# Query products of both batches moved ahead of all key products

## The edit

The tokens of both batches and the query weights (now in four parts) are loaded first. Both batches' tokens are normalised together, turned and evicted ahead of any context row, and the four query groups run ahead of the context's turns and of all keys. The small constants come by a transfer of their own on ScalarE's queue. Two filler matmuls go. Key products and tokens take other banks, and ScalarE, VectorE and GpSimd follow the new order. `wq_h` moves into memory of `w_h1`; expert 1 is loaded when batch 1's context is turned and the queries are multiplied, as the old wait also asked.

```diff
-WARM = (13, 3)
+WARM = (11, 3)
...
-                return (bank[4:6] + bS + bank[6:8])[j % 6]
+                return (bS + bank[6:8] + bank[4:6] + bS)[j]
...
-            return bS[c][:, 0:L] if b == 0 else bT[c][:, S:SK]
+            return bS[c][:, b * L:(b + 1) * L]
...
+            def load_queries(f):
+                sp.dma_start(wq[:, f, :, :], Wq[f].rearrange("p (c n) -> p c n", c=C)
+                             ).then_inc(wq_in[f], 16)
+
+            for b in range(B):
+                load_x(b)
+            load_queries(0)
 
             for r in range(CT):
                 sp.dma_start(ctx_raw[0:SR - ODD, 0, r, :],
                              ctx_in[0, 0:CT * (SR - ODD), :].rearrange("(p r) d -> p r d", r=CT)
                              [:, r, :]).then_inc(ctx_row[r], 16)
-            load_x(0)
-            sp.dma_start(raw0[:, 0:LINE + C * PART], Wk_first).then_inc(wk_in[0], 16)
-            load_keys(1)
-            load_keys(2)
-            load_keys(3)
+            for f in range(1, KPARTS):
+                load_queries(f)
+            for part in range(KPARTS):
+                load_keys(part)
             load_ctx(1, 0, SR - ODD)
             load_ctx(1, SR - ODD, SR)
-            load_x(1)
-            sp.dma_start(wq[:, :, :], Wq).then_inc(wq_in, 16)
...
-            sp.wait_ge(kvt_done, C * B)
+            sp.wait_ge(ctx_turned, C * B)
             sp.wait_ge(qproj, PAIRS // 2)
...
+            def turn_latents(b):
+
+                pe.wait_ge(latents_done, b + 1)
+                for c in range(C):
+                    pe.transpose(turned_latents(b, c), rows[0:L, b, CT, c * P:(c + 1) * P],
+                                 ident[0:L, 0:L]).then_inc(latents_turned, 1)
+
+            def turn_context(b):
+
+                if b == 1:
+                    pe.wait_ge(q_lo_done, 2)
+                for r in range(CT):
+                    pe.wait_ge(context_done, CT * b + r + 1)
                     for c in range(C):
-                        to = turned_context(b, c) if r < CT else turned_latents(b, c)
-                        at = r * SR if r < CT else 0
-                        mm = pe.transpose(to[:, at:at + n], rows[0:n, b, r, c * P:(c + 1) * P],
-                                          ident[0:n, 0:n])
+                        mm = pe.transpose(turned_context(b, c)[:, r * SR:(r + 1) * SR],
+                                          rows[0:SR, b, r, c * P:(c + 1) * P],
+                                          ident[0:SR, 0:SR])
                         if r == CT - 1:
                             mm.then_inc(ctx_turned, 1)
...
+                if b == 0 and j in (2, 3):
+
+                    pe.wait_ge(val_dve if j == 2 else val_act, 1)
+                if b == 0 and j in (4, 5):
+
+                    pe.wait_ge(q_lo_done, j - 1)
...
             def project_q(f):
 
                 to = q_bank(f)
+
+                def products(w, rows_of, first, last):
+                    for i in range(2):
+                        for c in range(C):
+                            mm = pe.matmul(to[:, i * N:(i + 1) * N], w[:, f, c, i * P:(i + 1) * P],
+                                           rows_of[:, c, :, S:SK],
+                                           start=(first and i == 0 and c == 0),
+                                           stop=(last and i == 1 and c == C - 1))
+                    return mm
+
+                pe.wait_ge(wq_hi, f + 1)
+                if f == 0:
+                    pe.wait_ge(lat_hi_act, 1)
+                    pe.wait_ge(lat_hi_dve, 1)
+                products(wq_h, kv_h, True, False)
+                if f > 0:
+                    products(wq_h, kv_l, False, False)
                 pe.wait_ge(wq_lo, f + 1)
+                mm = products(wq_l, kv_h, False, f > 0)
                 if f == 0:
-
-                    pe.wait_ge(kv_hi_dve, 1 + C)
-                    pe.wait_ge(kv_lo_dve, B)
-                if f == 2:
-
-                    pe.wait_ge(k_lo_done, PAIRS)
-                for i in range(2):
-                    j = 2 * f + i
-                    for c in range(C):
-                        cols = slice(j * P, (j + 1) * P)
-                        mm = three(to[:, i * N:(i + 1) * N], wq_h[:, c, cols], wq_l[:, c, cols],
-                                   kv_h[:, c, :, S:SK], kv_l[:, c, :, S:SK], c == 0, c == C - 1)
+                    pe.wait_ge(lat_lo, 1)
+                    mm = products(wq_h, kv_l, False, True)
                 mm.then_inc(qproj, 1)
...
-            turn_rows(0)
+            for b in range(B):
+                turn_latents(b)
             keep_clock(WARM[1])
 
+            for f in range(PAIRS // 2):
+                project_q(f)
+            turn_context(0)
             for j in range(HP):
...
-                    turn_rows(1)
-            for n in range(KT):
-                project_v(0, n)
-            for f in range(PAIRS // 2):
-                project_q(f)
-            for n in range(KT, 2 * KT):
+                    turn_context(1)
+            for n in range(2 * KT):
...
+            act.dma_start(small, small_in).then_inc(small_loaded, 16)
...
+            act.wait_ge(x_aggr, B)
+            act.activation(ve[0:L, :, CT], mv[0:L, :, CT, 1], ACT.Sqrt,
+                           bias=eps[0:L, 1:2], scale=1 + EPS).then_inc(x_root, 1)
+            query_weights_hi(0)
+            act.wait_ge(small_loaded, 16)
+            latents_in(kv_h).then_inc(lat_hi_act, 1)
+            latents_in(val).then_inc(lat_val_act, 1)
+            query_weights_hi(1)
+            query_weights_hi(2)
             act.wait_ge(c_aggr, CT)
             act.activation(ve[:, 0, 0:CT], mv[:, 0, 0:CT, 1], ACT.Sqrt, bias=eps[0:SR, 0:1]
                            ).then_inc(c_root, 1)
-            act.wait_ge(x_aggr, 1)
-            act.activation(ve[0:L, 0, CT:CT + 1], mv[0:L, 0, CT, 1:2], ACT.Sqrt,
-                           bias=eps[0:L, 1:2], scale=1 + EPS).then_inc(x_root, 1)
+            query_weights_hi(3)
             key_weights_hi(0)
             values_in(kv_h, 0).then_inc(kv_hi_act, 1)
             key_weights_hi(1)
             values_in(val, 0).then_inc(val_act, 1)
-            key_weights_hi(2)
-            key_weights_hi(3)
+            for f in range(PAIRS // 2):
+                queries_hi(f)
+                if f > 1:
+                    key_weights_hi(f)
             for j in range(PAIRS):
                 keys_hi(0, j)
                 if j == 2:
@@ -915,19 +948,12 @@
                 if j == 3:
                     act.activation(unread[:, :], neghalf[:, 0:1], ACT.Exp)
                     act.activation(tgate[:, :], gates, ACT.Tanh).then_inc(tanh_done, 1)
-                if j in (5, 6):
-                    query_weights_hi(j - 5)
-            for n in range(KT):
+                if j == 5:
+                    value_weights_hi(1)
...
+            def latents_in(dst):
+
+                dve.wait_ge(latents_turned, C * B)
+                return dve.tensor_scalar(dst[:, 1, :, S:SK],
+                                         bS[1][:, 0:N].rearrange("p (b l) -> p b l", b=B),
+                                         lnw[:, 2, 1:2], lnw[:, 3, 1:2], ALU.mult, ALU.add)
+
+            def latents_lo():
+
+                dve.wait_ge(lat_val_act, 1)
+                dve.wait_ge(lat_val_dve, 1)
+                for c in range(C):
+                    i = dve.tensor_tensor(kv_l[:, c, :, S:KW], val[:, c, :, S:KW],
+                                          plain(kv_h[:, c, :, S:KW]), ALU.subtract)
+                i.then_inc(lat_lo, 1)
...
+            for b in range(B):
+                latent_stats(b)
+            for b in range(B):
+                latent_var(b)
+            latents_rstd()
+            for b in range(B):
+                latent_norm(b)
+            dve.wait_ge(small_loaded, 16)
+            latents_in(kv_h).then_inc(lat_hi_dve, 1)
+            latents_in(val).then_inc(lat_val_dve, 1)
+            latents_lo()
             for r in range(CT):
                 context_stats(0, r)
                 if r > 0:
                     context_var(0, r - 1)
             context_var(0, CT - 1)
-            latent_stats(0)
             first_context_rstd()
             for r in range(CT):
                 context_norm(0, r)
-                if r == 0:
-                    latent_var(0)
-            first_latent_rstd()
-            latent_norm(0)
 
             values_in(kv_h, 0).then_inc(kv_hi_dve, 1)
             values_in(val, 0).then_inc(val_dve, 1)
             values_lo(0, 1)
+            for f in range(PAIRS // 2):
+                queries_lo(f)
             for r in range(CT):
                 context_stats(1, r)
             for r in range(CT):
                 context_var(1, r)
             context_eps(1)
-            latent_stats(1)
-            latent_var(1)
-            latent_eps(1)
             for r in range(CT):
                 context_norm(1, r)
-            latent_norm(1)
             for j in range(PAIRS):
```

(94 more changed lines are left out.)

35 lines of the change are left out of this document (7 added, 28 removed).

## The program it belongs to

```python
ln = _layernorm(latents, ln2_w, ln2_b)          # latents = _layernorm(x)
xn = _layernorm(ctx, ln1_w, ln1_b)
q = ln @ Wq                                     # 256 -> 1024
k, v = split(concatenate([xn, ln], axis=-2) @ Wkv)
w = softmax((q * scale) @ (k * scale).T)
x = x + tanh(g_xattn) * ((w @ v) @ Wo)
x = x + tanh(g_ffn) * experts(layernorm(x))     # one shared, top 2 of 4 routed
```

## The kernel as it stood

| | |
|---|---|
| time, median of 3 runs | 174.98 us (174.53 to 175.33) |
| profiled execution: its time / its span | 174.69 us / 172.9 us |
| TensorE busy | 166.4 us (96%) |
| ScalarE / VectorE / GpSimd busy | 108.8 / 107.1 / 72.2 us |
| granted TensorE clock, all cores | 1.0 |
| first key product begins | 10.26 us |

### One profiled run, no edit

The page is one execution under the profiler, slowest core; times in us unless marked ns, Lnnn a source line. Parts: engine busy times, 40 slices in busy tenths (PEclk is TensorE's granted clock), DMA queues, the critical chain, the costliest instruction groups (busy, mean ns, idle before and its releaser), DMA issues.

```text
span 172.9 us, 3530 instructions; the slowest of 8 cores (171.8 to 172.9 us)
## 1 busy us (share of the span) xinstructions
PE 166.4 (96%) x1312; PEld 141.8 (82%) x1312; DVE 107.1 (62%) x260; ACT 108.8 (63%) x237; POOL 72.2 (42%) x90
## 2 busy tenths in 40 slices
PE   6799999999999999999999899999999999999993
PEld 6668879967777777778777578859999999999993
DVE  2599753532866653355485574535899898986553
ACT  3184988355987697876475564545876876743350
POOL 2087857802799869998364333058000000000000
PEclk9999999999999999999999999999999999999999
DMA  4999170077004910000000000089999000000001
GB/s 81 254 305 311 40 225 0 0 221 293 4 0 131 349 38 0 4 0 0 0 4 0 0 6 0 4 250 311 292 325 349 14 4 0 0 4 0 4 0 53
DMA packets 3969, 16.74 MB, mean 97 GB/s; under 512 B 582, under 2 KB 1390, under 8 KB 3184
## 3 DMA queue, kind: packets, MB, share of 16 engines
q1 hardware_dynamic: 3942, 16.50, 30.2%
q10 hardware_dynamic: 10, 0.02, 0.1%
HBM read 16.29 MB, written 0.23 MB: 96 GB/s over the span
## 4 chain that ended last, share of the span: by engine, by line
PE 89%; DMA 3%; DVE 3%; ACT 2%; issue 1%; SPq 0%; POOL 0%
PE bank L424 17%; PE bank L426 16%; PE bank L425 16%; PE bank L560 8%; PE bank L603 8%; PE bank L577 8%; PE bank L476 4%; PE bank L485 4%; PE bank L468 4%; DMA ctx_raw<-in_ctx 3%; PE bank L439 1%; PE bank L766 1%; PE bank L768 1%; SPq L376 0%; PE bank L718 0%
## 5 line engine op out<-in xcount | busy, mean ns | idle before, releaser
L1122 DVE TENSOR_REDUCE nmax<-bank 112x1 f32<-112x487 f32 x32 | 19.8, 659 | 20.0 <-PE bank L560 20.0
L1443 POOL TENSOR_SCALAR prob<-prob,rinv 112x487 f32<-112x487 f32 x32 | 21.6, 690 | 23.7 <-DVE rinv L1129 23.7
L857 ACT ACTIVATE prob<-bank,nmax 112x487 f32<-112x487 f32 x32 | 21.1, 663 | 12.3 <-DVE nmax L1122 12.3
L425 PE MATMUL bank<-xnT_h,w_l 128*128 128x224 f32 (+1 forms) x94 | 25.7, 274 | 0.0
L426 PE MATMUL bank<-xnT_l,w_h 128*128 128x224 f32 (+1 forms) x94 | 25.7, 273 | 0.0
L424 PE MATMUL bank<-xnT_h,w_h 128*128 128x224 f32 (+1 forms) x94 | 25.7, 273 | 0.0
L1478 POOL TENSOR_TENSOR w_l<-raw,w_h 128x360 fp32r<-128x360 f32 x24 | 22.3, 960 | 5.4 <-ACT w_h L885 5.4
L1002 ACT ACTIVATE sl<-bank 128x224 f32<-128x224 f32 (+1 forms) x26 | 9.3, 356 | 17.3 <-PE bank L426 17.1
L426 PEld LDWEIGHTS bank<-xnT_l,w_h 128*128 128x128 f32 (+1 forms) x94 | 17.9, 190 | 0.0
L424 PEld LDWEIGHTS bank<-xnT_h,w_h 128*128 128x128 f32 (+1 forms) x94 | 17.8, 189 | 0.0
L425 PEld LDWEIGHTS bank<-xnT_h,w_l 128*128 128x128 f32 (+1 forms) x94 | 17.8, 189 | 0.0
(11 more groups left out here) (150 smaller groups left out, 413.2 us busy)
## 6 DMA issues: line engine op xcount, KB each, us to landing
raw<-in_experts SPq DMA_DIRECT2D x5, 1392.0 KB, 9.4
raw<-in_experts SPq DMA_DIRECT2D x5, 768.0 KB, 10.9
wq<-in_wq SPq DMA_DIRECT2D x1, 1024.0 KB, 9.2
raw<-in_wv SPq DMA_DIRECT2D x2, 512.0 KB, 10.5
raw<-in_wo SPq DMA_DIRECT2D x2, 512.0 KB, 6.0
raw<-in_wk SPq DMA_DIRECT2D x3, 256.0 KB, 5.8
ctx_raw<-in_ctx SPq DMA_DIRECT2D x3, 120.0 KB, 2.2
ctx_raw<-in_ctx SPq DMA_DIRECT2D x1, 360.0 KB
```

What stands on the lines that cost most here:

```text
L425: pe.matmul(out_ap, s_lo, m_hi, start=False, stop=False)
L857: act.activation(prob[:, n % 4, 0:SK], score_banks(b, j)[u][0:L, 0:SK], ACT.Exp, bias=nmax[:, n:n + 1], accum_out=rsum[:, n:n + 1]).then_i ...
L1122: dve.tensor_reduce(nmax[:, n:n + 1], score_banks(b, j)[u][0:L, 0:SK], AX.X, ALU.max, negate=True).then_inc(maxed, 1)
L1443: pool.tensor_scalar(prob[:, n % 4, 0:SK], prob[:, n % 4, 0:SK], rinv[:, n:n + 1], 1.0, ALU.mult, ALU.mult).then_inc(normed, 1)
```

## On the chip

New time over old: 1.0074, so slower.

| | before | after |
|---|---|---|
| time, median of 5 runs each | 174.71 us (174.53 to 175.33) | 176.03 us (175.72 to 176.83) |
| ratio after / before | | 1.0074, 95% interval 1.0046 to 1.0103 |
| profiled execution: its time / its span | 174.69 / 172.9 us | 176.83 / 175.0 us |
| mean span of the 8 cores in that execution | 172.3 us | 174.1 us |
| first key product, mean of the 8 cores | 9.49 us | 16.82 us |

The kernel became 1.3 us slower. The profiled execution of after was the slowest of its five: its mean span is 0.3 us above the mean of all five.

What follows compares the result with a forecast made beforehand. TensorE, busy for 96% of the span, was taken as the bound. Later keys 4.35 us plus a 1.0 us stall, less 5.3, 0.25 and 0.28 us taken out, gave -0.5 us, so 174.5 us, range 172.7 to 176.3 us.

Steps and rivals of the forecast that it cites:

- the likeliest outcome: Whole kernel: faster by over 0.5%, chance 0.40, against 0.32 for within 0.5% and 0.28 for slower by over 0.5%.
- the keys only 4.35 us later: Start of the key products: near 14.6 us instead of 10.26 us, because queries and context transposes now run ahead.
- First query product by about 7.3 us: Start of the query stage: both batches' tokens, normalised and turned, and the first group's weights needed by about 7.3 us.
- Queries' end at about 13.1 us: Query stage ahead of the keys: later groups go at GpSimd's pace, four weight remainders taking 5.1 us.
- the later query weights should come just in time or a little late: Loads in the query stage: early transfers are slow, last context row landed near 6.3 us before; no separate size given.
- Turns and evictions of the context, 1.45 us: Between queries and keys: context transposes 0.75 us and their evictions 0.7 us, with nothing to fill them.
- A stall of 1.0 us at the seventh key product: TensorE near 23.1 us: VectorE's query remainders (2.5 us) delay batch 1's context and the first key remainder, which frees the bank.
- Taken out behind the keys: TensorE's queue behind the keys: query products 5.3 us, second batch's token transposes 0.25 us, early key-product wait 0.28 us removed.
- The strongest slow way: Start of the kernel: query weights land 1.5 us later than assumed, keys begin past 16 us, time 176.0 us.

## Afterwards

### Why the prediction was wrong

The forecast was 174.5 us, 0.5 us below what it took as the time before; measured were 176.03 us, against 174.71 us before in the same set. Faster was called the likeliest outcome, and the kernel is slower by 0.74%; the time itself lies within the range of 172.7 to 176.3 us.

**The main cause.** The queries are a stage of 5.3 us of TensorE work (48 products at 0.11 us) that was put in front of the keys, but it begins no earlier than the context's turns (the transposes of its rows) began before. It is therefore paid in full in front, with its waits, and only its own length is given back behind. The keys began 7.33 us later in the mean of the cores (16.82 against 9.49 us), and the stage behind became 5.38 us shorter. The forecast had the keys only 4.35 us later. The 7.33 us are made up as follows, in means of the cores of the profiled executions:

- The first query product came at 8.11 us. Before, the first context row was turned at 7.32 us. The tokens of both batches, first to be loaded, were turned at 6.43 us, but their evictions and the high part of the first weights still had to follow, so they gave no lead but a lag of 0.80 us.
- From the first query product to the end of the queries it took 6.88 us for 5.3 us of products: 1.6 us of waiting, above all for high parts and remainders of the query weights.
- From the queries' end to the keys 1.82 us went by, against 2.17 us from the first turn to the keys before, which is 0.35 us less. So 0.80 + 6.88 - 0.35 = 7.33 us.

**What the runs showed of the 7.33 - 5.38 = 1.95 us lost.** With GpSimd's remainders left out, and the high parts multiplied in their place, the keys began at 15.19 us, and the kernel was level with the one before (ratio 1.0011, 0.9984 to 1.0038). A repeat of the changed kernel, in which the weights landed sooner, had them at 15.95 us. So GpSimd's work costs about 0.76 us; between two kernels that both held the later transfers back until the query weights had landed, it was 0.49 us (keys at 15.69 us with the remainders, 15.20 us without). The other 0.87 us, up to the 16.82 us of the first profile, I put down to the later landing of the query weights there. Two profiles of the same kernel suggest it: the first high part was begun 0.31 us later and the third 0.97 us later, the first query product came 0.31 us later and the query stage took 0.61 us longer. No run varied the landing alone without touching the rest. What is left, 15.19 - 9.49 - 5.38 = 0.32 us, is a loss even without either (with GpSimd's remainders left out the mean span of the cores was 172.6 us, against 172.3 us for the kernel before on the same chip): the new order had nothing to win even then.

**How GpSimd costs 0.76 us.** Of this, 0.45 us stand in the query stage (it ended at 14.08 us in the repeat and at 13.63 us with GpSimd silent), and 0.30 us between the context's first turn and the keys (1.87 against 1.57 us). With the remainders made but not waited for, the keys began at 15.93 us, so TensorE's waits on GpSimd are not the whole of it: the queries then ended at 13.99 us, since TensorE waited for the tokens' remainders from VectorE instead. With ScalarE's square root of the rows' variance issued ahead of the copy of the third weight part, the context rows were ready before the queries ended and the 0.30 us were gone, but the third copy, now behind that square root, began 0.77 us later and the queries ended 0.25 us later: keys at 15.89 us. So no run removed the rows' lateness alone. Only with GpSimd silent did the keys come at 15.19 us.

A second path thus goes through VectorE. Normalising three context rows took 3.0 to 4.1 us on the cores while GpSimd made remainders, and 1.06 us on all cores with it silent; the two subtractions for the tokens' remainders took 1.0 us in the mean of the repeat and 0.70 us with it silent. The Trainium skill, in SBUF — State Buffer, under Who interferes with whom, says that `tensor_scalar` can run in a 2-port mode of VectorE, which contends with GpSimd for a shared port pair, and that whichever instruction issues first holds the pair for its whole length while the other is blocked. The trace agrees with that: on the page's core of the first profile the rows took 1.08, 1.37 and 1.37 us, and all 20 rows of that profile that took over 1 us ended 0.15 to 0.16 us behind the end of a GpSimd instruction of about 1.3 us. In which mode VectorE ran, no run here shows.

Point by point, on the core of the page after (core 2):

- First query product by about 7.3 us: it was 7.98 us. The high part of the first weights was ready only at 7.05 us and the tokens' evictions at 7.84 us.
- Queries' end at about 13.1 us, by GpSimd's pace of 1.27 us for each remainder: the pace was right, but GpSimd stood idle for 1.17 and 1.45 us between remainders, since the second and third parts landed at 8.9 and 11.7 us. The end was near 15.6 us. This is the step that failed: "the later query weights should come just in time or a little late". The end was 2.5 us later than forecast on this core, 0.7 us of it from the first product, and still about 1 us later in the mean of the repeat.
- Turns and evictions of the context, 1.45 us: they took 2.04 us from the first turn to the keys, of which 0.25 us were a wait for VectorE's last row. That GpSimd would slow VectorE here was not foreseen at all.
- A stall of 1.0 us at the seventh key product, because VectorE makes query remainders first: only 0.20 us. The chain was right and its size wrong. It moves with the keys, so their late start didn't help it: VectorE ended the rows of batch 1 7.7 us behind the first key product, and not 8.9 us (23.5 - 14.6), both here and with GpSimd's remainders left out, where the keys began 2.3 us earlier on this core and the stall was again 0.20 us.
- Taken out behind the keys, 5.3 + 0.25 + 0.28 = 5.83 us, less the stall: measured 5.38 us net. With the forecast stall the sum would have been 4.83 us, so this half was better than forecast by 0.55 us.
- The strongest slow way named keys beginning past 16 us, because the query weights land 1.5 us later, and 176.0 us. The direction is what happened: keys at 16.82 us in the mean, 176.03 us. That the figure fits so well is partly luck, since the keys on this core came at 17.66 us, some 1.5 us later than this way had them, while the stall came out 0.8 us smaller than forecast. What had too little weight is that 1 MB of query weights and 1.3 us of GpSimd for each part form one serial path, on which a delay in either adds.

What stays open: in the second set of runs, on a chip whose granted clock was 0.97 to 0.98, the change cost 0.3% and not 0.7%. The kernel before was not profiled there, so it isn't known how much of that is the weights' landing. The clock has a part in it: it was 0.970 in the mean for the kernel before and 0.979 for the changed one, which on 166 us of busy TensorE is worth up to 1.5 us in favour of the change (an estimate from these two clocks).

### What to carry to other kernels

- Moving work from behind a stage to in front of it pays only for idle time that it fills. Compare when its first product can begin with when the work that it displaces began: here 8.1 us for the queries against 7.3 us for the context's turns, so a stage of 5.3 us filled no idle time and delayed all that follows.
- Work put at the start runs at the pace of its supplies (a load, then a copy, then a remainder, part by part on one engine), while the same work in the middle of the kernel found them ready and ran at 0.11 us for a product.
- When two paths end within half a microsecond of each other, relieving one shows little, and an experiment that relieves both tells whether they matter. Look at what the engine waited for next, and at what the edit itself put late: here a square root moved ahead of a copy freed one path by 0.30 us and held the other by 0.25 us.

### What the runs showed of the hardware

- VectorE's normalising of a 125x256 row took 0.35 us with GpSimd silent (three in 1.06 us) and up to 1.54 us beside GpSimd's subtraction of 128x512 elements. GpSimd's own instruction mostly stayed at 1.27 to 1.35 us, and took at most 1.44 us in the two profiles of the changed kernel. Each row that took over 1 us ended 0.15 to 0.16 us behind the end of a GpSimd instruction.
- When the same transfers of the query weights landed varied by core and execution: the copy of the third part began between 9.2 and 11.7 us in two profiles of the same kernel.
- In each of the twelve executions of the two kernels in which the later transfers were held back until the query weights had landed, two to six cores were granted a clock of about 0.84 (mean of the execution), often two of a die while its other two kept 1.00. In the two that were profiled the clock was 0.99 to 1.00 up to 20 us, with TensorE busy without a pause from 16 us on, and 0.81 from 22 us on. The changed kernel had this in one of its fifteen executions, with GpSimd's remainders left out it was three of ten, and the kernel before had it in one of eighteen and none of nineteen. So it goes with the pause in the transfers, but not with that alone; by what way was not tested.
